# Seven PSUM banks as one pool, projections normalised on GpSimd, VectorE's chains as single steps and full-array matmuls, in a fused attention and int8 feed-forward kernel

## The chip, the core and the metric

The kernel runs on one core of one Trainium2 chip. The metric is the device time of one execution in microseconds, the median of three runs. TensorE multiplies matrices and writes PSUM; VectorE and ScalarE read PSUM and write SBUF; GpSimd works on SBUF alone; SyncE issues most DMAs.

## The reference

Cut and condensed. Input x is (4, 512, 256) in bfloat16: 16 tiles of 128 tokens. There are 16 query heads and 4 key/value groups of width 16.

```python
q, k, v = x @ Wq + bq, x @ Wk + bk, x @ Wv + bv      # then rotary embedding of q and k
attn = einsum('bikgd,bjkd->bkgij', qg, k) * scale     # causal mask, softmax over j in fp32
out  = einsum('bkgij,bjkd->bikgd', p, v) @ Wo
x = layernorm(x + out)
scale8 = max(absmax(x), 1e-7) / 127; q8 = clip(round(x / scale8), -128, 127)
ffn  = (q8 @ weight.T) * scale8 * w_scale + bias      # as float16
x = layernorm(x + ffn)
```

## The kernel before

The 16 token tiles run through one long pipeline. Every engine has its own list of steps, written out by hand as words such as `F36` or `W7` (table `ORDER`), and works through it strictly in turn; semaphores tie the lists together. The letters used below are these.

- `P` projects a tile to q, k, v: two matmuls of 384 columns (L800) and a third that adds the bias (L803), whose operands `ones` and `bqkv` have one row. ScalarE copies the result out (`p`, L534), GpSimd or VectorE rotates it (`R`), `T` transposes it (L812), ScalarE copies that out (`t`, L538).
- `F`, a front: raw scores of 128 rows against all keys so far (L831) plus the causal mask (L832), only to find each row's maximum. VectorE takes the maxima (`X`, L647, a TENSOR_REDUCE of `front_ps`). There are 176 fronts. Where two fronts of one row block lie in neighbouring banks, one `X` reads both: `reduces()` makes 137 `X` of the 176 fronts, 39 of them pairs.
- `K` on GpSimd splits the maxima into a high and a low part, `G` transposes them (L837, an output of 32 rows), `f` copies them out and a DMA (`g`) writes them as rows of the queries, so that the score matmul subtracts them.
- `S`, a score (L771 for the diagonal block, L774 otherwise), `E` on ScalarE, its exponential (L528), `W`, its product with v (L792); 160 of each. `r` and `N` divide by the sums.
- The dense part runs over nine groups of tiles, seven of two tiles and two of one: `U` transposes the attention output, `M` multiplies by Wo and adds x, `s` takes mean and variance (BN_STATS and BN_AGGR), `m` on GpSimd makes the reciprocal root, `a` normalises, `B` makes the absolute maximum (L683), the scale (L688) and its reciprocal (L693), `Q` on GpSimd and `q` quantise, `D` and `d` transpose, `L` and `l` multiply and scale, `H` adds bias and x, `Z` is the second statistics, `z` its root, `Y` the second normalisation and `O` the store. For the last three groups (`FAST`) VectorE does `a`, `H` and `Y`; for the first six ScalarE does `a` (L553, straight from PSUM) and GpSimd `H` and `Y`.

PSUM has eight banks: two for scores (`SCORE_RING`), three for fronts (`FRONT_RING`), one for `P`, `T` and `G` (`side_ps`), one for the dense part and `P1` to `P3` (`dense_ps`), one for `W` (`mix_ps`). A score waits until the exponential two before it is done, a front until the `X` that read its bank is done:

```python
need(pe, probs_ok, u + 1 - SCORE_RING)
...
pe.wait_ge(max_ok, REDUCE_OF[u - FRONT_RING] + 1)
```

A dense step waits in the same way for the step before it in `dense_ps`; `M` holds that bank until `a` has read it.

Inside one step VectorE waits for itself, since each part reads what the last one wrote:

```python
dve.tensor_reduce(amax[:, part], x1[:, part, :], AX.X, ALU.max, apply_absolute_value=True).then_inc(amax_ok, len(ms))
...
dve.wait_ge(amax_ok, done)
dve.tensor_scalar(qsc[:, part], amax[:, part], Q_EPS, 1.0 / 127.0, ALU.max, ALU.mult).then_inc(qsc_ok, len(ms))
dve.wait_ge(qsc_ok, done - before)
...
dve.reciprocal(qrec[:, part], qsc[:, part]).then_inc(qrec_ok, len(ms))
```

The statistics steps `s` and `Z` do the same: BN_STATS of each tile, a wait for them, a one-element MEMSET (`fence`), BN_AGGR of each tile.

## Time and profile before

| | |
|---|---|
| time, median of 3 runs (lowest to highest) | 157.56 us (157.41 to 159.85) |
| span of the profiled execution | 156.1 us |
| TensorE, busy | 134.8 us, 86% |
| VectorE, busy | 138.1 us, 89% |
| ScalarE, busy | 123.6 us, 79% |
| GpSimd, busy | 92.5 us, 59% |
| granted TensorE clock | 1.00 up to 140 us, 0.54 after |

Each of the three times is an execution's own time, from start to end; the span of the profiled one runs from its first to its last instruction, so the median stands 1.5 us above it for what lies around the instructions. A busy engine is one with an instruction in flight; instructions on one engine overlap, so a record that starts before the one ahead of it has ended means that the engine did not wait.

### The profile page before, as it was taken

To read this page: it belongs to the slowest core of one execution; us is meant where nothing else is said; L and a number is where in the kernel's file an instruction comes from. 1 tells how busy PE (TensorE), PEld (TensorE's weight loads), DVE (VectorE), ACT (ScalarE), POOL (GpSimd) and SP (SyncE) were. 2 spreads that over 40 slices of the span, in tenths; PEclk is the share of its full clock that TensorE was granted. 3 is DMA by queue.
4 is the path that set the end of the run, shared out by engine and by line. 5 is a ranking of instruction groups with operands and counts; after the bars stand their busy time and mean duration, and the time that the engine had idled before them with its cause. 6 is when DMAs were issued, how large, how long until landed. Compare 5 with 4: busy or idle time off the path is not lost.

```text
span 156.1 us, 4891 instructions
## 1 busy us (share of the span) xinstructions
PE 134.8 (86%) x1700; PEld 89.7 (57%) x1704; DVE 138.1 (89%) x335; ACT 123.6 (79%) x244; POOL 92.5 (59%) x204
## 2 busy tenths in 40 slices
PE   7778999999999999999999999899999898973320
PEld 6243755746676866656576786575786555551000
DVE  3469889998899999999999999999999997988893
ACT  3364689999798999997999999899999899970000
POOL 1079947228536933888196889280797647670922
PEclk9999999999999999999999999999999999996555
DMA  4899000000000000100000000000001221200113
GB/s 149 270 399 361 22 11 6 19 17 11 19 19 4 0 4 12 29 19 5 4 19 4 19 16 7 4 2 21 4 21 22 85 74 67 71 2 0 67 67 134
DMA packets 10233, 8.15 MB, mean 52 GB/s; under 512 B 6113, under 2 KB 9442, under 8 KB 10082
## 3 DMA queue, kind: packets, MB, share of 16 engines
q1 hardware_dynamic: 9922, 7.41, 14.9%
q10 hardware_dynamic: 288, 0.43, 0.8%
q8 instruction: 14, 0.23, 0.6%
q14 instruction: 9, 0.07, 0.2%
HBM read 4.56 MB, written 2.10 MB: 43 GB/s over the span
## 4 chain that ended last, share of the span: by engine, by line
PE 54%; DVE 34%; issue 4%; ACT 3%; DMA 2%; POOLq 0%; POOL 0%; DVEq 0%; ACTq 0%
DVE nmax L647 16%; PE front_ps L831 15%; PE score_ps L774 9%; PE score_ps L771 6%; PE mix_ps L792 5%; DVE stat L601 4%; PE side_ps L812 3%; PE side_ps L800 3%; PE dense_ps L870 2%; DMA xt<-in_xT 2%; DVE amax L683 2%; DVE fo L719 2%; PE side_ps L803 2%; ACT prob L528 2%; PE front_ps L832 2%
## 5 line engine op out<-in xcount | busy, mean ns | idle before, releaser
L528 ACT ACTIVATE prob<-score_ps 128x512 bf16<-128x512 f32 x160 | 89.8, 605 | 7.1 <-PE score_ps L774 3.3
L647 DVE TENSOR_REDUCE nmax<-front_ps 128x1 f32<-128x320 f32 (+21 forms) x137 | 88.1, 678 | 5.6 <-PE front_ps L832 3.9
L831 PE MATMUL front_ps<-qkA 128*128 128x384 bf16 (+9 forms) x172 | 50.9, 329 | 2.3 <-DVE nmax L647 1.9
L774 PE MATMUL score_ps<-qkA 128*128 128x512 bf16 x96 | 35.3, 381 | 1.3 <-ACT prob L528 0.5
L792 PEld LDWEIGHTS mix_ps<-qkv,prob 128*128 128x128 bf16 x640 | 27.1, 96 | 8.8 <-issue 0.9
L832 PE MATMUL front_ps<-tab 128*128 128x32 bf16 (+2 forms) x176 | 31.9, 184 | 0.3
L792 PE MATMUL mix_ps<-qkv,prob 128*128 128x17 bf16 x640 | 31.7, 171 | 0.3 <-DVE att L663 0.3
L771 PE MATMUL score_ps<-qkA,kD 128*128 128x128 bf16 x256 | 24.3, 219 | 1.3 <-ACT prob L528 1.2
L831 PEld LDWEIGHTS front_ps<-qkA 128*128 128x128 bf16 x176 | 17.0, 96 | 11.7 <-issue 5.3
L832 PEld LDWEIGHTS front_ps<-tab 128*128 128x128 bf16 x176 | 17.0, 97 | 2.6
L538 ACT ACTIVATE qkA<-side_ps 128x1024 bf16<-128x1024 bf16 x16 | 16.6, 1040 | 2.3 <-PE side_ps L812 2.2
L771 PEld LDWEIGHTS score_ps<-qkA,kD 128*128 128x128 bf16 x256 | 15.3, 97 | 5.1 <-ACT prob L528 3.4
L449 POOL TENSOR_TENSOR rot<-qkv,tab 128x320 bf16<-128x320 bf16 x14 | 10.4, 746 | 10.9 <-DVE roped L632 7.3
L774 PEld LDWEIGHTS score_ps<-qkA 128*128 128x128 bf16 x96 | 8.9, 96 | 7.1 <-ACT prob L528 3.1
L431 POOL TENSOR_TENSOR rstd<-vare,mhalf 128x2 f32<-128x2 f32 (+1 forms) x18 | 12.1, 674 | 0.6
L453 POOL TENSOR_TENSOR rot<-qkv,tab 128x160 bf16<-128x160 bf16 x28 | 12.2, 456 | 0.0
L468 POOL TENSOR_TENSOR att<-mixs,rden 128x256 bf16<-128x256 f32 x13 | 8.0, 621 | 7.0 <-DVE rden L655 7.0
L427 POOL TENSOR_TENSOR vare<-mom,epsc 128x2 f32<-128x2 f32 (+1 forms) x18 | 3.6, 199 | 12.6 <-DVE mom L605 12.6
L505 POOL TENSOR_TENSOR f<-fo,bfc 128x512 f16<-128x512 f32 x6 | 7.6, 1269 | 5.6 <-DVE fo L719 5.6
L473 POOL TENSOR_TENSOR nmax<-nmax 128x16 bf16<-128x16 f32 x16 | 3.5, 221 | 11.4 <-DVE nmax L647 11.4
L491 POOL TENSOR_SCALAR ratio<-x,qrec 128x256 bf16<-128x256 bf16 x12 | 5.6, 480 | 7.7 <-DVE qrec L693 7.7
L534 ACT ACTIVATE qkv<-side_ps 128x384 bf16<-128x384 f32 x13 | 6.4, 496 | 4.4 <-PE side_ps L803 4.4
(73 smaller groups left out, 194.9 us busy)
## 6 DMA issues: line engine op xcount, KB each, us to landing
out<-fo SPq DMA_DIRECT2D x7, 256.0 KB, 2.1
kD<-in_own SPq DMA_DIRECT2D x3, 512.0 KB, 7.6
xres<-in_x SPq DMA_DIRECT2D x1, 1024.0 KB, 9.3
kD<-qkA SPq DMA_DIRECT2D x64, 16.0 KB, 1.9
xt<-in_xT SPq DMA_DIRECT2D x1, 768.0 KB, 6.9
qkA<-peakT SPq DMA_DIRECT2D x32, 4.0 KB
xt<-in_xT SPq DMA_DIRECT2D x2, 128.0 KB, 3.8
out<-fo SPq DMA_DIRECT2D x2, 128.0 KB, 2.1
```

The lines of the kernel that those rows point to most:

```text
L431: pool.tensor_tensor(root[:, part], var_eps[:, part], mhalf[:, two], ALU.pow).then_inc(rooted, len(ms))
L449: pool.tensor_tensor(r1, a, cosr[:, i:i + 1, :].unsqueeze(1).broadcast_to([128, GROUPS, GH + 1, DH]), ALU.mult).then_inc(cos_ok, 1)
L453: pool.tensor_tensor(r2[:, :, :, to], a[:, :, :, of], sinr[:, i:i + 1, to].unsqueeze(1).broadcast_to([128, GROUPS, GH + 1, DH // 2]), ALU. ...
L468: pool.tensor_tensor(att[:, u, :].rearrange("p (h d) -> p h d", d=DH), shares[:, :, 0:DH], rden[:, u % SUMS_RING, :].unsqueeze(2).broadcas ...
L528: act.activation(prob[:, u % PROB_RING, :].rearrange("p (h t c) -> p t h c", h=GH, c=SUB), score_ps[u % SCORE_RING][:, :].rearrange("p (t ...
L538: act.activation(qkA[:, u // TILES, :, TOK * (u % TILES):TOK * (u % TILES + 1)], side_half.rearrange("p (b c) -> p b c", c=TOK), ACT.Copy) ...
L647: dve.tensor_reduce(to, src, AX.X, ALU.max, negate=True).then_inc(max_ok, 1)
L771: mm = pe.matmul(score_ps[u % SCORE_RING][:, TOK * t:TOK * (t + 1)], kD[:, tile % OWN_RING, g, t, :], qkA[:, n, t, TOK * i:TOK * (i + 1)], ...
L774: mm = pe.matmul(score_ps[u % SCORE_RING][:, :].rearrange("p (t c) -> p t c", c=TOK), qkA[:, n, GH + g, TOK * j:TOK * (j + 1)], qkA[:, n, ...
L792: mm = pe.matmul(mixed[:, GH * g + h, :], pr[:, h, :], qkv[:, tile - tile % TILES + j, g, VAT:VAT + VA], start=(j == 0 and g == 0 and h == ...
L831: pe.matmul(bank, queries, qkA[:, n, GH + g:GH + g + fit, 0:wide], start=True, stop=False)
L832: mm = pe.matmul(bank[:, :, wide - SUB:wide], sel, tri.unsqueeze(1).broadcast_to([128, fit, SUB]), start=False, stop=True)
```

## The change

- The seven banks other than `mix_ps` become one pool, `pool_ps`. Each TensorE step that fills a bank carries its bank in the table (`F36.0` is front 36 in bank 0). It waits until the step that held this bank before is emptied, by ScalarE (`act_free`) or VectorE (`dve_free`).
- Every front has its own `X`: 176 instead of 137. The table allows pairs (`XX`), but has none.
- For the first six groups ScalarE copies `M` out whole (`m`, six copies of 512 columns into `xs`), VectorE takes the statistics from `xs`, and GpSimd normalises (`a`, twelve TENSOR_SCALARs). ScalarE's twelve `a` go. GpSimd's product `shift` (mean times root) goes too: both normalisations add the negative mean first.
- `s`, `B` and `Z` are taken apart into `s v`, `B C c` and `Z V`, each a step of its own in the list. The `fence` MEMSETs go.
- `ones` and `bqkv` get 128 rows, zero below the first, and the maxima get 128 columns, so that L803 and L837 fill the whole array. GpSimd clears these at the start, and SyncE's issue of the bias waits for it.
- All five lists are in a new order.

```diff
-SCORE_RING = 2
-FRONT_RING = 3
+POOL_BANKS = 7
+PRE_RING = 4
...
+        def wait_bank(pe, step):
+            if step in HELD:
+                engine, place = emptied(HELD[step])
+                pe.wait_ge(act_free if engine == "act" else dve_free, place + 1)
...
-        bqkv = sb("bqkv", [1, PC], bf16)
-        ones = sb("ones", [1, 128], bf16)
+        bqkv = sb("bqkv", [128, PC], bf16)
+        ones = sb("ones", [128, 128], bf16)
...
-                    pe.transpose(side_half[0:GROUPS * SUBS * 2, 0:TOK],
-                                 nmax[:, u, :, :].rearrange("p g t -> p (g t)").bitcast(bf16), ident).then_inc(side_full, 1)
+                    pe.transpose(bank((kind, u), half=True)[:, 0:TOK],
+                                 nmax[:, u, :, :, :].rearrange("p a g t -> p (a g t)").bitcast(bf16), ident).then_inc(filled, 1)
...
-                elif kind == "a":
-                    ms, part, done = tiles_of(u)
-                    act.wait_ge(shift_ok, 2 * done)
-                    for m in ms:
-                        one = act.activation(x1[:, m, :], dense_ps[:, (m - ms[0]) * HID:(m - ms[0] + 1) * HID], ACT.Identity,
-                                             bias=shift[:, m:m + 1], scale=rstd[:, m:m + 1])
+                elif kind == "m":
+                    wait_full(act, ("M", u))
+                    need(act, x1_ok, done - PRE_RING)
+                    at = ms[0] % PRE_RING
+                    act.activation(xs[:, at:at + len(ms), :], bank(("M", u))[:, 0:HID * len(ms)].rearrange("p (m c) -> p m c", c=HID),
+                                   ACT.Copy).then_inc(act_free, 1)
...
+                    for m in ms:
+                        pool.tensor_scalar(x1[:, m, :], xs[:, m % PRE_RING, :], nmean[:, m:m + 1], rstd[:, m:m + 1], ALU.add, ALU.mult)\
+                            .then_inc(x1_ok, 1)
...
+                elif kind == "v":
+                    ms, part, done = tiles_of(u)
+                    dve.wait_ge(stat_ok, done)
+                    for m in ms:
+                        dve.bn_aggr(mom[:, m, :], stat[:, m, :]).then_inc(mom_ok, 1)
...
+                elif kind == "C":
+                    ms, part, done = tiles_of(u)
+                    dve.wait_ge(amax_ok, done)
+                    dve.tensor_scalar(qsc[:, part], amax[:, part], Q_EPS, 1.0 / 127.0, ALU.max, ALU.mult)\
+                        .then_inc(qsc_ok, len(ms))
+                elif kind == "c":
+                    ms, part, done = tiles_of(u)
+                    dve.wait_ge(qsc_ok, done)
+                    dve.reciprocal(qrec[:, part], qsc[:, part]).then_inc(qrec_ok, len(ms))
...
-        B1 X80 X81 X82 q1 X83 X84 d1 X85 Z0 X86 l1 X87 X88 s2 X89 X90 r6 X91 X92 X93 B2 X94 X95 q2 X96 X97 d2 X98 r7 X99 l2
...
+        s2 X102 v2 q1 X103 X104 X105 d1 X106 X107 r6 B2 X108 C2 l1 c2 X109 X110 X111 X112 q2 X113 X114 X115 X116 X117 d2 Z1
```

VectorE around the quantisation of group 2 before: `amax`, `qsc`, `qrec` are the three parts of `B2`, a reduce into `128x2` of this stretch is a pair of fronts, one into `128x1` a single front.

```order
L605 BN_AGGR mom<-stat 128x2 x2
L647 TENSOR_REDUCE nmax<-front_ps 128x1 x2
L655 RECIPROCAL rden<-mixs 128x16
L647 TENSOR_REDUCE nmax<-front_ps 128x1
L647 TENSOR_REDUCE nmax<-front_ps 128x2
L647 TENSOR_REDUCE nmax<-front_ps 128x1
L683 TENSOR_REDUCE amax<-x 128x2
L688 TENSOR_SCALAR qsc<-amax 128x2
L693 RECIPROCAL qrec<-qsc 128x2
L647 TENSOR_REDUCE nmax<-front_ps 128x2
```

And VectorE around the same `B2` now.

```order
L679 TENSOR_SCALAR q8T<-pool_ps 128x512
L608 TENSOR_REDUCE nmax<-pool_ps 128x1 x2
L616 RECIPROCAL rden<-mixs 128x16
L652 TENSOR_REDUCE amax<-x 128x2
L608 TENSOR_REDUCE nmax<-pool_ps 128x1
L657 TENSOR_SCALAR qsc<-amax 128x2
L688 SCALAR_TENSOR_TENSOR fo<-pool_ps,qsc,wsc 128x256 x2
L662 RECIPROCAL qrec<-qsc 128x2
L608 TENSOR_REDUCE nmax<-pool_ps 128x1 x4
```

The three parts no longer stand in a row: a reduce, then group 1's two scalings, stand between them; and the pairs are gone.

TensorE near the end before, from the fifth-last score on (L774 is score 155, the L771 are the last four, L861 is `D6`, L870 is `L6`).

```order
L774 MATMUL score_ps<-qkA 128x512
L771 MATMUL score_ps<-qkA,kD 128x128 x4
L792 MATMUL mix_ps<-qkv,prob 128x17 x8
L771 MATMUL score_ps<-qkA,kD 128x128 x4
L792 MATMUL mix_ps<-qkv,prob 128x17 x4
L861 MATMUL dense_ps<-tab,q 128x128 x4
L771 MATMUL score_ps<-qkA,kD 128x128 x8
L870 MATMUL dense_ps<-wf,q8T 128x256 x4
```

TensorE now, shortly after the last front (L798 is `G15`, L823 is `D4`, L804 is `U7`, L833 is `L4`, L815 and L817 are `M7`, L745 are scores 144 to 148, the next L823 is `D5`).

```order
L798 MATMUL pool_ps<-tab,nmax 128x128
L823 MATMUL pool_ps<-tab,q 128x128 x4
L762 MATMUL mix_ps<-qkv,prob 128x17 x4
L804 MATMUL pool_ps<-tab,att 128x128 x2
L833 MATMUL pool_ps<-wf,q8T 128x256 x4
L815 MATMUL pool_ps<-xres,tab 128x256
L817 MATMUL pool_ps<-wo,attT 128x256 x2
L745 MATMUL pool_ps<-qkA 128x512 x5
L823 MATMUL pool_ps<-tab,q 128x128 x4
```

`D4` stood before front 165 and `L4` before front 167; both now stand after the last front, 175, ahead of sixteen scores. `D6` stood ahead of two scores and now stands ahead of eight.

## Rows read from the trace of the kernel before

**Rows 1.** Page, part 1: busy time and share of each engine.

```profile
PE 134.8 (86%) x1700; PEld 89.7 (57%) x1704; DVE 138.1 (89%) x335; ACT 123.6 (79%) x244; POOL 92.5 (59%) x204
```

**Rows 2.** Page, part 4: the chain that ended last, by engine.

```profile
PE 54%; DVE 34%; issue 4%; ACT 3%; DMA 2%; POOLq 0%; POOL 0%; DVEq 0%; ACTq 0%
```

**Rows 3.** Stretches: length, busy PE, PEld, DVE, ACT, POOL; clock, DMA share, GB/s.

```profile
9.40:124.80 115.40, 111.30 (x1458) 75.61 (x1460) 109.37 (x233) 104.78 (x209) 75.60 (x160) 1.00 0.12 35
124.80:141.10 16.30, 13.54 (x187) 9.02 (x184) 14.18 (x51) 14.41 (x29) 9.90 (x23) 1.00 0.16 52
141.10:156.10 15.00, 3.20 (x13) 0.94 (x13) 10.86 (x37) 0.38 (x1) 5.42 (x12) 0.51 0.20 70
```

**Rows 4.** VectorE's costliest group, 9.4 to 124.8 us: busy, mean ns, idle before.

```profile
L647 DVE TENSOR_REDUCE nmax<-front_ps 128x1 f32<-128x320 f32 (+21 forms) x137 | 88.1, 678 | 5.6 <-PE front_ps L832 3.9
```

**Rows 5.** Reduces by form: single fronts, and pairs of the same.

```profile
L647 DVE TENSOR_REDUCE nmax<-front_ps 128x1 f32<-128x512 f32 x8 | 5.5, 684 | 0.1
...
L647 DVE TENSOR_REDUCE nmax<-front_ps 128x2 f32<-128x1024 f32 x4 | 4.9, 1223 | 0.0
...
L647 DVE TENSOR_REDUCE nmax<-front_ps 128x1 f32<-128x352 f32 x8 | 4.1, 515 | 0.1
...
L647 DVE TENSOR_REDUCE nmax<-front_ps 128x2 f32<-128x704 f32 x4 | 3.6, 888 | 0.1
```

**Rows 6.** Timeline of VectorE: one quantisation step and one statistics step.

```profile
82.61 0.69 DVE L683 TENSOR_REDUCE amax<-x 128x2 f32<-128x512 bf16 x1
83.40 0.17 DVE L688 TENSOR_SCALAR qsc<-amax 128x2 bf16<-128x2 f32 x1
83.68 0.17 DVE L693 RECIPROCAL qrec<-qsc 128x2 f32<-128x2 bf16 x1
83.76 1.60 DVE L647 TENSOR_REDUCE nmax<-front_ps 128x2 f32<-128x896 f32 x2
...
92.03 0.76 DVE L601 BATCH_NORM_STATS2 stat<-dense_ps 128x6 f32<-128x256 f32 x2
92.83 0.18 DVE L605 BATCH_NORM_AGGREGATE mom<-stat 128x2 f32<-128x6 f32 x1
```

**Rows 7.** Timeline of TensorE around a bias matmul (start, duration).

```profile
60.72 0.49 PE L800 MATMUL side_ps<-wqkv,xt 128*128 128x384 bf16 x2
61.14 0.33 PE L803 MATMUL side_ps<-bqkv,ones 1*128 1x384 bf16 x1
61.41 0.34 PE L831 MATMUL front_ps<-qkA 128*128 128x384 bf16 x1
61.58 0.22 PE L832 MATMUL front_ps<-tab 128*128 128x128 bf16 x1
```

**Rows 8.** Timeline of TensorE around a transposition of the maxima.

```profile
64.14 0.19 PE L832 MATMUL front_ps<-tab 128*128 128x64 bf16 x1
64.26 0.23 PE L837 MATMUL side_ps<-tab,nmax 128*32 128x128 bf16 x1
64.42 0.34 PE L831 MATMUL front_ps<-qkA 128*128 128x384 bf16 x1
```

**Rows 9.** Timeline: a VectorE scale beside a GpSimd sum.

```profile
133.14 1.27 POOL L505 TENSOR_TENSOR f<-fo,bfc 128x512 f16<-128x512 f32 x1 [1.40 <-DVE fo L719]
133.66 0.78 DVE L688 TENSOR_SCALAR qsc<-amax 128x2 bf16<-128x2 f32 x1
```

**Rows 10.** Timeline of VectorE between the last group's `q` and `d`.

```profile
147.05 0.23 DVE L705 TENSOR_SCALAR q<-ratio 128x256 bf16<-128x256 bf16 x1
147.53 0.48 DVE L719 SCALAR_TENSOR_TENSOR fo<-dense_ps,qsc,wsc 128x256 f32<-128x256 f32 x1 [0.25 <-PE dense_ps L870]
...
149.03 0.28 DVE L710 TENSOR_SCALAR q8T<-dense_ps 128x256 bf16<-128x256 bf16 x1
```

**Rows 11.** Groups by form: ScalarE's normalisation of one tile, GpSimd's scaling of one.

```profile
L553 ACT ACTIVATE x<-dense_ps,shift,rstd 128x256 bf16<-128x256 f32 x12 | 6.2, 573 | 0.0
...
L491 POOL TENSOR_SCALAR ratio<-x,qrec 128x256 bf16<-128x256 bf16 x12 | 5.6, 480 | 7.7 <-DVE qrec L693 7.7
```

More of the change, by code:

```diff
@@ L68 @@
 FRONTS = [unit for u in range(ALL) for unit in front_units(u)]
-def reduces():
-    out, k = [], 0
-    while k < len(FRONTS):
-        u, t, g, fit, wide = FRONTS[k]
-        pair = (MERGE and fit * wide >= 250 and k % FRONT_RING < FRONT_RING - 1 and g + 2 * fit <= GROUPS
-                and (not out or out[-1][1] == 1) and all(FRONTS[j][:2] != (u, t) for j, n in out[-2:] if n == 2))
-        out.append((k, 2 if pair else 1))
-        k += out[-1][1]
-    return out
-REDUCES = reduces()
-REDUCE_OF = {k + a: x for x, (k, n) in enumerate(REDUCES) for a in range(n)}
-LAST_REDUCE = {FRONTS[k][0]: x for x, (k, n) in enumerate(REDUCES)}
 FIRST_SCORE = {u: SCORES.index((u, 0, 0)) for u in range(ALL)}
-LAST_SCORE = {u: SCORES.index((u, u % TILES, GROUPS - 1)) for u in range(ALL)}
+LAST_SCORE = {u: SCORES.index((u, TILE[u] % TILES, GROUPS - 1)) for u in range(ALL)}
 FAST = range(len(DENSE) - FAST_GROUPS, len(DENSE))
@@ L738, in _ @@
                         dve.wait_ge(h2_ok, done)
-                    statistics(u, stat2, mom2, [h2[:, m, :] for m in ms], stat2_ok, mom2_ok)
+                    for m in ms:
+                        dve.bn_stats(stat2[:, m, :], h2[:, m, :]).then_inc(stat2_ok, 1)
+                elif kind == "V":
+                    ms, part, done = tiles_of(u)
+                    dve.wait_ge(stat2_ok, done)
+                    for m in ms:
+                        dve.bn_aggr(mom2[:, m, :], stat2[:, m, :]).then_inc(mom2_ok, 1)
                 elif kind == "Y":
@@ L754, in _ @@
             for kind, u in steps("tensor"):
-                for _ in range(KEEP_WARM.get((kind, u), 0)):
-                    pe.matmul(front_ps[:, 0:TOK], heat[:, :], heat[:, :], start=True, stop=True)
-                if in_dense((kind, u)):
-                    need(pe, dense_free, dense_at(kind, u))
-                elif kind in "PTG":
-                    need(pe, side_free, side_at(kind, u))
+                if kind != "W":
+                    wait_bank(pe, (kind, u))
+                    filled, _ = full((kind, u))
                 if kind == "S":
                     tile, j, g = SCORES[u]
-                    n, i = tile // TILES, tile % TILES
-                    need(pe, probs_ok, u + 1 - SCORE_RING)
+                    n, i = TILE[tile] // TILES, TILE[tile] % TILES
                     if u == FIRST_SCORE[tile]:
                         pe.wait_ge(peak_in[i], 32 * (n + 1))
-                    if FOLD and j == i:
+                    if j == i:
                         if g == 0:
@@ L775, in _ @@
                                        qkA[:, n, GH + g, TOK * j:TOK * (j + 1)],
-                                       qkA[:, n, 0:SUBS, TOK * i:TOK * (i + 1)], start=True, stop=j < i)
-                    if j == i and not FOLD:
-                        mm = pe.matmul(score_ps[u % SCORE_RING][:, :], ident, causal, start=False, stop=True)
-                    mm.then_inc(scored, 1)
+                                       qkA[:, n, 0:SUBS, TOK * i:TOK * (i + 1)], start=True, stop=True)
+                    mm.then_inc(filled, 1)
@@ L834, in _ @@
-                    mm.then_inc(fronted, 1)
+                    n, i = TILE[tile] // TILES, TILE[tile] % TILES
+                    wait_emptied(pe, ("T", TILE[tile]))
+                    to = bank((kind, u))[:, 0:fit * wide].rearrange("p (e w) -> p e w", w=wide)
+                    queries = qkA[:, n, t, TOK * i:TOK * (i + 1)]
+                    pe.matmul(to, queries, qkA[:, n, GH + g:GH + g + fit, 0:wide], start=True, stop=False)
+                    mm = pe.matmul(to[:, :, wide - SUB:wide], sel, tri.unsqueeze(1).broadcast_to([128, fit, SUB]),
+                                   start=False, stop=True)
```

515 lines of the change are left out of this document (232 added, 283 removed).

## Prediction

> **What bounds the kernel now.** I read the page's busy shares first, then the stretches, then single rows. No engine is alone at the top: VectorE is busy 89% of the span, TensorE 86%, ScalarE 79% [rows 1], and the chain that ended last runs 54% on TensorE and 34% on VectorE [rows 2]. So the work passes from one to the other, and each waits a little, often. The stretches show where [rows 3]: from the first reduce to the last (9.4 to 124.8 us, 115.4 us) VectorE is busy for 109.4 and TensorE for 111.3; then 16.3 us in which the last scores and the dense chains of the last groups end; then 15.0 us of one chain of the last tile, in which VectorE works 10.9 and TensorE 3.2. In the first stretch VectorE's costliest group is the reduce, 88.1 us of 109.4, and it is also where VectorE stands idle, 5.6 us [rows 4]. A second kind of waiting hides in the records: where VectorE runs freely, a record starts some 0.09 us before the last one ends (the reciprocal at 83.68 lasts 0.17, the reduce behind it starts at 83.76), and where it waits for itself there is a gap [rows 6]. The 137 reduces last 137 x 0.678 = 92.9 us and are busy 88.1, so they overlap each other by 4.8 us where 137 x 0.09 = 12 would be possible; part of the missing 7.2 lies against other steps. I take half of it as hidden waits, so 9.2 us of waits stand before reduces, between the visible 5.6 and 5.6 + 7.2 = 12.8. TensorE's granted clock is 1.00, its upper level of 2.4 GHz, up to the last chain [rows 3], so the clock has nothing to give in the long stretch.
>
> **The change part by part.** The sum is made on the span of 156.1 us; the median is 1.5 us above it.
>
> Term 1, pairs taken apart. VectorE gets 39 more reduces. Two singles of 352 last 2 x 515 = 1030 ns, their pair 888; two of 512 last 1368, their pair 1223 [rows 5]: 143 ns more by the records. One of the two starts overlaps by some 90 ns [rows 6], which leaves about 55 ns. 39 x 0.055 = 2.1 us, all of it on VectorE's path. Ends: 0, since a pair must wait for two fronts and frees two banks at once, and 39 x 0.143 = 5.6. I take +2.1.
>
> Term 2, chains taken apart. In the quantisation the maximum starts at 82.61, the scale at 83.40, the reciprocal at 83.68 [rows 6]. Back to back the 0.69 record would let the scale start after 0.60 instead of 0.79, and the 0.17 record the reciprocal after 0.08 instead of 0.28: 0.39 us of waiting per group, and five groups lie in the stretch: 1.9. In the statistics two BN_STATS start at 92.03, last 0.76 and BN_AGGR starts at 92.83, a gap of 0.04 in place of an overlap of 0.09: 0.13 us, nine times (six `s`, three `Z`): 1.2. The `fence` hides behind BN_AGGR and gives nothing. Now a reduce or a dense step stands in each place. I take -3.1; ends 0 (the reduce put between waits for its own front) and -3.1.
>
> Term 3, waits before reduces. Two things feed it. First TensorE itself: the two projection matmuls of 384 columns start at 60.72, the bias at 61.14, the next at 61.41, and a full-array matmul of 384 columns gives way after 0.17 (61.41 to 61.58) [rows 7]. Three should take 0.51 and take 0.69: 0.18 us lost at the one-row matmul, half ahead of it, half behind. At the transposition of the maxima, 64 columns hold TensorE for 0.12 and the 128 columns behind them for 0.16 [rows 8]; at 0.17 for 384 these would be 0.03 and 0.06: 0.19 lost. In the stretch lie twelve `P` and fifteen `G`: 2.2 + 2.9 = 5.1 us that TensorE gets back if the full array does away with it. Second the banks: counted from the tables, a front may be written 2.8 reduces ahead on average before and 3.8 now, a score exactly 2 exponentials ahead before and 3.4 now, and `M` no longer keeps its bank until a normalisation is through. Ends: 0 and 9.2. TensorE has 111.3 of 115.4 us filled and keeps some 106 of them, so the waits can't vanish; I take half, -4.6.
>
> Here the Trainium skill speaks against the padding. "TensorE: Matmul & The Clock Gate", section "Why this matters for your kernels", says that a single matmul over 32 rows takes the same time as one over 128, and its section "LDWEIGHTS (loading the stationary operand)" that the time of a load goes by its columns, not its rows; by that, filling the array gives nothing and the time is the first rival's. The trace agrees as to the records themselves, which last 0.33 and 0.34, and disagrees as to the starts beside them, which come late; I go by the starts.
>
> Term 4, work that changes sides of the last reduce. `q`, `d` and `l` of group 4 move behind it, `Z` of group 3 moves ahead of it. By the same kinds of durations these are some 1.4 and 0.8 us, so -0.6 here and +0.6 in the tail.
>
> Term 5, the tail (31.3 us from the last reduce). Up to the last attention division (141.1) VectorE is busy 14.2 of 16.3 us [rows 3]: it gains four statistics gaps and three quantisation chains, 0.5 + 1.2 = 1.7, and loses 0.6. ScalarE is busy 14.4 of 16.3 there, so the exponentials could set a floor of their own; more scores in flight lower it. Behind it, the last `q` ends at 147.28 and `d` starts at 149.03, since three steps of group 7 (scaling, bias, sum, from 147.53) stand between [rows 10]; the new list puts two normalisations there (`Y6`) and the three steps earlier, under the last group's wait for GpSimd: I take half of the 1.75 us, -0.9. Against it, the chain of group 4 now stands on TensorE ahead of sixteen scores, as `D6` does ahead of eight. 1.7 - 0.6 + 0.9: I take -2.0; ends +2 (third rival) and -4.
>
> At nothing: GpSimd gets twelve normalisations (480 ns for the nearest row [rows 11], 5.8 us) and loses twelve small products; it is busy 75.6 of 115.4 us [rows 3], and of its steps `K` releases scores: by the tables eleven or more fronts lie between a tile's last front and its first score (none for the last tile, whose `K` stands behind `a5`, which by the list starts three reduces, some 2 us, before `K` could, and lasts about as long). If that cover were gone, each of six `a` would hold `K` and TensorE up by about 1 us. ScalarE loses twelve activations of 573 ns [rows 11] and gains six copies of twice the columns; it is not the bound. GpSimd's new MEMSETs and VectorE's third one lie in the first microseconds, in which both wait for inputs.
>
> GpSimd can also hold VectorE: a scale of 0.17 us lasted 0.78 while a GpSimd sum ran from 133.14 to 134.41, and ended with it [rows 9]. Eighteen such short steps (scale and `q`) meet 5.8 us more of GpSimd in 115, with half a 0.48 us step to wait: 18 x 0.05 x 0.24 = 0.2 us, too little for a term.
>
> Sum: +2.1 - 3.1 - 4.6 - 0.6 - 2.0 = -8.2; 156.1 - 8.2 = 147.9 us of span, and 1.5 more: **149.4 us**.
>
> **The rivals.** First, the padding gives nothing and TensorE, 111.3 of 115.4 us busy, stays the bound: term 3 is near zero. For it: the one-row record lasts no longer than the full one (0.33 and 0.34 [rows 7]), so the late starts beside it could have another cause, such as a wait for the bias's own operands. Against it: they come late at the transposition too, which has other operands [rows 8]. 149.4 + 4.6 = 154.0. This is what the page cited above would have.
>
> Second, the end on the other side: more and smaller reduces, each with a wait of its own. VectorE is the engine with the most work, and gets 39 instructions more; if term 1 is at its record price (+5.6), the steps put into the chains wait for their own fronts (term 2 at 0), and each new reduce brings the mean wait of the old ones (9.2 / 137 = 0.07, x 39 = +2.7) while the tail stays, it is 157.6 + 5.6 + 2.7 - 0.6 + 0.6 = 165.9. It decides if reduces still overlap no better than now. For it: 88.1 of 109.4 us are reduces. Against it: overlap is the rule where the front lies ready, and TensorE gets 5 us and two more banks to have it ready.
>
> Third, the tail gives it back: sixteen scores wait behind `D4`, `L4`, `U7` and `M7`, and these behind VectorE. Then what the chains gain goes into waits for TensorE at each transposition, VectorE's 1.4 us of group 4 come on top, and two more hand-overs of 0.25 (the idle time before 147.53 [rows 10]): term 5 is +2, the time 153.4. For it: sixteen exponentials take 8 us (29 activations in 14.4 [rows 3]), and the last chain starts only behind them. Against it: VectorE reaches `d4` early in its list, some 3 us behind the last reduce.
>
> Fourth, half and half: pairs at +5.6, waits -2, tail 0: 157.6 + 5.6 - 3.1 - 2 - 0.6 + 0.6 = 158.1, no change that can be told. Fifth, more than I take: term 3 at -8 and the tail at -4: 144.0.
>
> **How the numbers follow.** A measurement of this kernel can tell about 2%, 3.2 us, from no change, so faster means under 154.4. Chances: the forecast and what lies around it, 147 to 152, 0.54; the first rival 0.12 (a third of it beyond the bound); the third 0.09; the fifth 0.10; the fourth 0.10; the second 0.05. Faster 0.54 + 0.08 + 0.09 + 0.10 = 0.81, same 0.04 + 0.10 = 0.14, slower 0.05. The range reaches from the fifth to just above the first, 144.0 to 155.0, and leaves out the fourth, the second and the lower half of the fifth, 0.20.
>
> **What would show it.** In the changed kernel's profile: starts after the bias matmul and after `G` 0.17 and 0.06 apart (term 3's first half); 176 reduces whose idle time is under 3 us and whose last one starts near 117; no gap of 0.1 us before `qsc`, `qrec` and BN_AGGR; the last attention division 14 to 15 us after the last reduce and the last `d` about 0.7 us after the last `q`. It is wrong if reduces wait as long as before, if GpSimd's `K` or `a` stand last in waits, or if exponentials thin out behind `D4`.

## The result, and the profile after

The changed kernel takes 148.9 us (median of 4 runs, 148.1 to 149.7); the kernel before, run beside it, 158.4. The ratio is 0.942, with a 95% interval of 0.935 to 0.949: faster, by some 9 us. The forecast was 149.4. Executions that took over 1.5% longer than the fastest of the same kernel are left out of every ratio in this text; that is four of the six without the padding, two of the six with glued chains, and at most one of any other variant.

The profiled execution of the changed kernel took 148.1 us, its span is 146.3. Busy shares and the chain that ended last, by engine (they answer to [rows 1, 2]):

```profile
PE 125.4 (86%) x1704; PEld 89.5 (61%) x1704; DVE 133.5 (91%) x357; ACT 116.4 (80%) x238; POOL 97.9 (67%) x206
...
PE 52%; DVE 36%; issue 4%; ACT 2%; POOL 2%; DMA 1%; POOLq 0%; SPq 0%; DVEq 0%
```

The same three stretches as [rows 3], from the first reduce to the end of the last, from there to the last attention division, and the last chain; the columns are the same:

```profile
9.09:118.50 109.41, 105.72 (x1483) 76.17 (x1482) 106.31 (x262) 101.07 (x210) 79.31 (x165) 1.00 0.15 44
118.50:133.05 14.55, 10.43 (x158) 7.49 (x156) 13.88 (x45) 10.10 (x22) 10.55 (x18) 1.00 0.01 2
133.05:146.30 13.25, 2.24 (x13) 0.80 (x13) 9.51 (x33) 0.38 (x1) 5.48 (x14) 0.58 0.24 79
```

The long stretch is 6.0 us shorter (115.4 to 109.4), the next 1.75 (16.3 to 14.55), the last chain 1.75 (15.0 to 13.25); the head gives 0.3. In the long stretch TensorE has 25 matmuls more in its records and is busy 5.6 us less. VectorE has 29 instructions more and is busy 3.1 us less.

VectorE's costliest group, which answers to [rows 4]:

```profile
L608 DVE TENSOR_REDUCE nmax<-pool_ps 128x1 f32<-128x288 f32 (+15 forms) x176 | 87.9, 556 | 4.0 <-PE pool_ps L791 3.7
```

176 reduces are busy for 87.9 us, where 137 were for 88.1. They last 176 x 0.556 = 97.9 us, so they overlap by 10.0, where it was 4.8. If one counts, reduce by reduce, how much later it starts than 0.085 us before the end of the record ahead, 9.3 us of waits stand before the reduces of the kernel before, in 48 places, and 5.2 now, in 16.

One quantisation step of VectorE in the timeline (start, duration), as in [rows 6]:

```profile
64.49 0.68 DVE L652 TENSOR_REDUCE amax<-x 128x2 f32<-128x512 bf16 x1
65.08 0.68 DVE L608 TENSOR_REDUCE nmax<-pool_ps 128x2 f32<-128x512 f32 x1
65.68 0.16 DVE L657 TENSOR_SCALAR qsc<-amax 128x2 bf16<-128x2 f32 x1
65.75 0.45 DVE L608 TENSOR_REDUCE nmax<-pool_ps 128x1 f32<-128x288 f32 x1
66.11 0.15 DVE L662 RECIPROCAL qrec<-qsc 128x2 f32<-128x2 bf16 x1
66.18 0.43 DVE L608 TENSOR_REDUCE nmax<-pool_ps 128x1 f32<-128x288 f32 x1
```

Each record starts before the one ahead of it has ended; the gaps of [rows 6] are gone. TensorE around a transposition of the maxima and around a bias matmul, as in [rows 7, 8]:

```profile
61.82 0.38 PE L742 MATMUL pool_ps<-qkA,kD 128*128 128x128 bf16 x4
62.04 0.22 PE L798 MATMUL pool_ps<-tab,nmax 128*128 128x128 bf16 x1
62.10 0.45 PE L762 MATMUL mix_ps<-qkv,prob 128*128 128x17 bf16 x12
...
67.31 0.49 PE L769 MATMUL pool_ps<-wqkv,xt 128*128 128x384 bf16 x2
67.64 0.33 PE L772 MATMUL pool_ps<-bqkv,ones 128*128 128x384 bf16 x1
67.80 0.30 PE L790 MATMUL pool_ps<-qkA 128*128 128x320 bf16 x1
```

Two projections of 384 columns hold TensorE for 0.33 us, the bias for 0.16, where it was 0.42 and 0.27; the transposition gives way after 0.06, where it was 0.16.

### The profile page after: what moved, and what is told of

The parts are those of the page before. It is cut to its first block, busy times and chain, and to the rows that moved or that the text cites. A ratio compares the mean times of both kernels' runs of the same rounds, so it can differ in the third digit from the quotient of the medians.

```text
span 146.3 us, 4935 instructions
## 1 busy us (share of the span) xinstructions
PE 125.4 (86%) x1704; PEld 89.5 (61%) x1704; DVE 133.5 (91%) x357; ACT 116.4 (80%) x238; POOL 97.9 (67%) x206
## 4 chain that ended last, share of the span: by engine, by line
PE 52%; DVE 36%; issue 4%; ACT 2%; POOL 2%; DMA 1%; POOLq 0%; SPq 0%; DVEq 0%
DVE nmax L608 15%; PE pool_ps L790 14%; PE pool_ps L745 10%; PE mix_ps L762 6%; PE pool_ps L742 6%; PE pool_ps L782 4%; DVE fo L688 3%; DVE stat L709 3%; PE pool_ps L769 3%; PE mix_ps L726 2%; PE pool_ps L791 2%; DVE amax L652 2%; DVE stat L631 2%; DVE q L674 2%; PE pool_ps L817 2%
## 5 line engine op out<-in xcount | busy, mean ns | idle before, releaser
L608 DVE TENSOR_REDUCE nmax<-pool_ps 128x1 f32<-128x288 f32 (+15 forms) x176 | 87.9, 556 | 4.0 <-PE pool_ps L791 3.7
L519 ACT ACTIVATE prob<-pool_ps 128x512 bf16<-128x512 f32 x160 | 82.2, 648 | 4.9 <-PE pool_ps L745 3.6
L790 PE MATMUL pool_ps<-qkA 128*128 128x384 bf16 (+9 forms) x176 | 50.1, 330 | 0.3 <-ACT qkA L528 0.2
L745 PE MATMUL pool_ps<-qkA 128*128 128x512 bf16 x96 | 29.9, 378 | 2.6 <-DMA qkA<-peakT 1.8
L791 PE MATMUL pool_ps<-tab 128*128 128x32 bf16 (+2 forms) x176 | 31.8, 184 | 0.0
L790 PEld LDWEIGHTS pool_ps<-qkA 128*128 128x128 bf16 x176 | 16.9, 96 | 9.0 <-ACT prob L519 0.8
L742 PE MATMUL pool_ps<-qkA,kD 128*128 128x128 bf16 x256 | 21.3, 219 | 1.0 <-DVE nmax L608 1.0
L791 PEld LDWEIGHTS pool_ps<-tab 128*128 128x128 bf16 x176 | 17.0, 97 | 2.4
L528 ACT ACTIVATE qkA<-pool_ps 128x1024 bf16<-128x1024 bf16 x16 | 16.4, 1041 | 2.6 <-PE pool_ps L782 2.5
L742 PEld LDWEIGHTS pool_ps<-qkA,kD 128*128 128x128 bf16 x256 | 15.2, 97 | 3.5 <-DVE nmax L608 1.2
L745 PEld LDWEIGHTS pool_ps<-qkA 128*128 128x128 bf16 x96 | 8.3, 96 | 7.7 <-DVE nmax L608 2.6
```

The costliest lines, as they stand in the source:

```text
L519: act.activation(prob[:, u % PROB_RING, :].rearrange("p (h t c) -> p t h c", h=GH, c=SUB), bank(("S", u)).rearrange("p (t h c) -> p t h c" ...
L528: act.activation(qkA[:, u // TILES, :, TOK * (u % TILES):TOK * (u % TILES + 1)], bank(("T", u), half=True).rearrange("p (b c) -> p b c", c ...
L608: dve.tensor_reduce(to, src, AX.X, ALU.max, negate=True).then_inc(dve_free, 1)
L742: mm = pe.matmul(bank((kind, u))[:, TOK * t:TOK * (t + 1)], kD[:, tile % OWN_RING, g, t, :], qkA[:, n, t, TOK * i:TOK * (i + 1)], start=Tr ...
L745: mm = pe.matmul(bank((kind, u)).rearrange("p (t c) -> p t c", c=TOK), qkA[:, n, GH + g, TOK * j:TOK * (j + 1)], qkA[:, n, 0:SUBS, TOK * i ...
L790: pe.matmul(to, queries, qkA[:, n, GH + g:GH + g + fit, 0:wide], start=True, stop=False)
```

## The experiments

Each kernel below was timed against the kernel before on its own chip; the numbers that count are the ratios, with their 95% intervals. 0.01 of a ratio is 1.6 us.

### The changed kernel again

> The changed kernel as it is, a control for the other runs of this chip: 148.9 us, 0.94 of the kernel before. Both theories expect the same.

Ratio 0.940 (0.936 to 0.945), 148.4 us. This is the measure for every variant of the changed kernel below.

### The padding, both ways

```diff
-  pe.matmul(bank((kind, u))[:, 0:PC], ones[:, :], bqkv[:, :], start=False, stop=True)
+  pe.matmul(bank((kind, u))[:, 0:PC], ones[0:1, :], bqkv[0:1, :], start=False, stop=True)
...
-  pe.transpose(bank((kind, u), half=True)[:, 0:TOK], nmax[:, u, :, :, :] ...
+  pe.transpose(bank((kind, u), half=True)[0:GROUPS * SUBS * 2, 0:TOK], nmax[:, u, 0, :, :] ...
```

> The changed kernel with the padding alone undone: the bias matmul multiplies one row again, the transposition of the maxima gives 32 rows again. My theory (a matmul that fills only part of the array costs the ones beside it some 0.18 us): TensorE loses 0.18 us at each of twelve projections and 0.19 at each of fifteen transpositions in the long stretch, 5.1 us; TensorE is short there, so most of it comes back as waits before reduces: 2 to 4.5 us more than the control, 151 to 153.5. Rival (the padding gives nothing, the late starts had another cause): within 0.7 us of the control, and the starts after the bias matmul stay 0.17 us apart.

Ratio 0.957 (0.948 to 0.966): 0.0163 more than the control, 2.6 us (by the two intervals some 1 to 4). The timeline of TensorE shows the lost time come back, around a bias matmul of one row:

```profile
71.71 0.48 PE L769 MATMUL pool_ps<-wqkv,xt 128*128 128x384 bf16 x2
72.12 0.33 PE L772 MATMUL pool_ps<-bqkv,ones 1*128 1x384 bf16 x1
72.39 0.50 PE L769 MATMUL pool_ps<-wqkv,xt 128*128 128x384 bf16 x2
```

Three matmuls take 0.68 (71.71 to 72.39), where three full ones take 0.49. The record of the one-row matmul is as long as that of the full one; the starts beside it are late.

The same edit the other way round, on the kernel before:

```diff
-  bqkv = sb("bqkv", [1, PC], bf16)
-  ones = sb("ones", [1, 128], bf16)
-  nmax = sb("nmax", [128, ALL, GROUPS, SUBS], fp32)
+  bqkv = sb("bqkv", [128, PC], bf16)
+  ones = sb("ones", [128, 128], bf16)
+  nmax = sb("nmax", [128, ALL, 4, GROUPS, SUBS], fp32)
```

> The kernel before with the padding alone: bias matmul and transposition of the maxima over the full array, orders, banks and pairs as before. My theory (each partial matmul costs the ones beside it 0.18 us, and TensorE is short in the long stretch): 5.1 us of TensorE come free, and about half of it shows, as the 2.6 us did that the changed kernel lost without it: 1.5 to 3.5 us less than the kernel before. Rival (the padding pays only where the orders leave TensorE as the bound): within 0.8 us of the kernel before.

Ratio 0.983 (0.977 to 0.990): 2.7 us less than the kernel before. It lies in the long stretch, which is 112.8 us here (9.69 to 122.53) and 115.4 before; the waits before reduces, counted as above, are 7.2 us here and 9.3 before. The padding is worth 2.6 to 2.7 us under either set of orders, and the first rival falls.

### One reduce per front, in the kernel before

```diff
-MERGE = True
+MERGE = False
...
-  ... X21 X22 X23 r0 X24 ...
+  ... X28 X29 X30 r0 X31 ...      (an X that was a pair becomes two)
```

> The kernel before with a reduce of its own for each of the 176 fronts, all else as before. My theory (term 1): 39 more reduces at 0.055 us on VectorE's path, 2.1 us more than before, between 0 and 5.6. Rival (a pair waits for two fronts and holds two banks, which costs more than the longer records): 0 to 2 us less than before.

Ratio 0.996 (0.992 to 1.000): 0.7 us less, between 1.3 less and nothing. The reduces of this kernel:

```profile
L651 DVE TENSOR_REDUCE nmax<-front_ps 128x1 f32<-128x288 f32 (+15 forms) x176 | 89.2, 558 | 6.5 <-PE front_ps L836 5.7
```

VectorE is busy with them 1.1 us longer than with 137 (89.2 against 88.1 [rows 4]), not 2.1 or 5.6, and the kernel is not slower. The rival was nearer than my term.

### The chains glued together again

```diff
-  X57 X58 X59 s0 X60 v0 X61 ... X68 B0 X69 C0 X70 c0 X71
+  X57 X58 X59 s0 v0 X60 X61 ... X68 B0 C0 c0 X69 X70 X71      (so in all nine groups)
```

> The changed kernel with VectorE's chains glued together again: BN_AGGR stands right behind its BN_STATS, scale and reciprocal right behind their maximum, in all nine groups. My theory (term 2: each gap is VectorE time on the path): five quantisations at 0.39 us and nine statistics at 0.13 in the stretch, 3.1 us, and 1.7 in the tail: 3 to 4.8 us more than the control, 152 to 153.7. Rival (the gaps overlap waits that come anyway): 0 to 1 us more than the control.

Ratio 0.966 (0.959 to 0.973): 4.1 us more than the control, as my theory had it. But the place is another. From the first reduce to the end of the last this kernel needs 110.2 us (9.48 to 119.70), the control 109.3 (9.08 to 118.36): 0.9 us. The reduces' idle time falls from 3.9 us to 2.7, so a part of the gaps only takes the place of waits for fronts. The rest is behind the last reduce: from there to the end it is 31.3 us here, 27.9 in the control. VectorE, TensorE and ScalarE there, in the timeline:

```profile
125.94 0.77 DVE L660 TENSOR_SCALAR qsc<-amax 128x2 bf16<-128x2 f32 x1
126.81 0.17 DVE L665 RECIPROCAL qrec<-qsc 128x2 f32<-128x2 bf16 x1
126.91 1.21 DVE L677 TENSOR_SCALAR q<-ratio 128x512 bf16<-128x512 bf16 x1
...
124.58 1.24 PE L748 MATMUL pool_ps<-qkA 128*128 128x512 bf16 x5
128.27 0.38 PE L826 MATMUL pool_ps<-tab,q 128*128 128x128 bf16 x4 [2.45 <-DVE q L677]
...
129.00 1.08 ACT L522 ACTIVATE prob<-pool_ps 128x512 bf16<-128x512 f32 x2 [1.45 <-PE pool_ps L748]
```

`D5` (L826) stands in TensorE's list ahead of eleven scores. VectorE comes to `q5` (L677) at 126.91, in the control at 123.98. Of these 2.9 us, 1.3 are the later end of the reduces, and 1.15 lie between the maximum `B6` and `q5` (125.16 to 126.91, in the control 123.38 to 123.98): gluing also puts the scale and the reciprocal of group 6, the first two lines above, ahead of `q5`. So this run prices the gaps together with the steps that they displace. `D5` waits 2.45 us for it, the scores stand behind `D5`, and ScalarE runs dry. The last sixteen exponentials need 11.3 us (124.99 to 136.24), in the control 8.1 (123.67 to 131.73). TensorE's granted clock is 0.50, its lower level of 1.2 GHz, from 129.21 to 132.62, so a part of this may be the clock's. This is the mechanism of my third rival, with `D5` in place of `D4`.

### The old limits on the pool

```diff
                 if kind == "S":
+                    if u >= 2:
+                        wait_emptied(pe, ("S", u - 2))
...
+                    if u >= 3:
+                        wait_emptied(pe, ("F", u - 3))
```

> The changed kernel with the old limits put back on its pool of banks: a score waits until the exponential two before it is done, a front until the reduce three before it is done; banks and orders stay. My theory (the deeper run-ahead feeds part of the 4.6 us of waits that I take away, and thins out the exponentials at the end): 1.5 to 4 us more than the control, 150.4 to 152.9, with exponentials in the last scores 0.54 us apart in place of 0.48. Rival (the banks give nothing, since the new orders and the padding carry it): within 0.7 us of the control.

Ratio 1.150 (1.142 to 1.157): 33 us more than the control. Neither theory came near. The waits of VectorE, TensorE and what they wait for (sum, times, longest):

```profile
DVE nmax L608 <- PE pool_ps L795: 24.7, 29, 1.8
...
PE pool_ps L747 <- ACT prob L519: 8.5, 18, 1.0
PE pool_ps L744 <- ACT prob L519: 5.0, 14, 0.6
```

The new orders set scores and fronts in bursts (up to five scores in a row, where it was three at most). With two scores in flight a burst holds TensorE until ScalarE has worked it off, the fronts behind it are late, and VectorE stands idle for them 29 times. So the run says that the new orders can't do without the pool; what the pool gives by itself it doesn't say.

### The old orders in the new code, with and without the pool

For that the old lists were put into the changed code: each pair of reduces as two, chain parts in a row, `m` behind `M` in ScalarE's list, `a` behind `m` in GpSimd's. First with the old roles of the banks:

```diff
-  P0.0 P1.1 P2.2 P3.3 T0.4 T1.5 F0.6 F1.0 F2.1 F3.2
+  P0.5 P1.6 P2.6 T0.5 P3.6 F0.2 T1.5 F1.3 F2.4 F3.2
```

> The changed code (one reduce per front, normalisation on GpSimd, padding) with the old orders and the old roles of the banks: scores in two, fronts in three, one for P, T and G, one for the dense part; the parts of a chain stand in a row. My theory (terms 1 and 3a alone are in): 2.1 - 2.6 = -0.5 against the kernel before, 155 to 159.5. Rival (the code's edits, not banks and orders, carry the gain): under 153.

Ratio 1.009 (1.005 to 1.014): 1.5 us slower than the kernel before, a little outside my range. Then with the pool:

> The kernel of the run before this one with its banks alone changed: the seven as one pool, each step in the bank that was emptied longest ago by the trace of the kernel before. My theory (half of the waits before reduces went through padding and banks): 1 to 2.5 us less than with the old roles. Rival one (banks alone give nothing under the old orders, which were laid out for two and three): within 0.8 us of it. Rival two (the pool carries the change, the orders little): 5 us less or more.

Ratio 1.003 (0.999 to 1.007): 1.1 us less than with the old roles (by the two intervals 0.2 to 2.0). The banks alone give about that under the old orders. Padding and single reduces together should have given 0.983 x 0.996 = 0.979, if they add; the old-role run is 0.030 above it, 4.8 us. No run takes these 4.8 us apart, but a group of VectorE in it shows a new wait that is long enough for most of them:

```profile
L632 DVE BATCH_NORM_STATS2 stat<-xs 128x6 f32<-128x256 f32 x12 | 4.5, 419 | 3.6 <-ACT xs L545 3.6
```

The statistics now read ScalarE's copy of `M`, and the old list of VectorE has them right behind `M`: six waits, 3.6 us. In the changed kernel, whose list has them later, the control shows 0.2 us in the same group. I had put ScalarE's copy at nothing; it is at nothing only where the list leaves room for it. The run with the pool also shows that fewer waits before the reduces are not yet a gain: counted as above they are 4.3 us there, less than the 5.2 of the changed kernel, and it is no faster than the kernel before. Counted for every step of VectorE from the first reduce to the end of the last, the waits are 14.0 us in the kernel before, 12.4 in this run and 5.8 in the changed kernel.

### Local edits to the old order

By then the pieces seemed to add up: the new orders are worth 0.9404 - 1.0025 = -0.062, 9.8 us, of which the chains 4.1 and the copy 3.3 (by the records of the run with the pool) to 4.4 (with the overlap that is lost, as I took it then; counted as above it is 3.8). So both were mended in the old VectorE list alone:

```diff
-  X42 X43 X44 ... X58 s0 v0 X59 X60 X61 ... X71 B0 C0 c0 X72 X73
+  X42 X43 X44 ... X58 X59 X60 X61 s0 X62 v0 ... X71 B0 X72 C0 X73 c0
```

> The old orders on the pool of banks with two local edits to VectorE's list alone: the parts of every chain stand apart with one other step between where there is one, and the statistics of the first six groups stand three steps later, so that ScalarE's copy of M is ready. My theory now (padding 2.6, unpairing 0.6, banks 1.0, chains 4.1 us gained, and a wait of 4.4 us for the copy that the new orders hide; these add up to the change but for about a microsecond): 158.9 - 4 - 3 to 4.4 = 150.4 to 152. Rival (the gain lies in the new orders as a whole, in which fronts and scores come in bursts, and local edits bring little): 154.5 to 157.

Ratio 1.075 (1.067 to 1.083): 11 us slower than without the edits. My theory falls, and the rival was too mild. The timeline around one group, GpSimd, TensorE and VectorE:

```profile
65.52 0.20 POOL L427 TENSOR_TENSOR vare<-mom,epsc 128x2 f32<-128x2 f32 x1 [3.27 <-DVE mom L637]
...
71.09 0.58 PE L805 MATMUL pool_ps<-tab,att 128*128 128x128 bf16 x4 [3.02 <-POOL att L462]
...
72.14 1.27 DVE L675 TENSOR_SCALAR q<-ratio 128x512 bf16<-128x512 bf16 x1 [1.99 <-POOL ratio L486]
```

GpSimd's list has the root (`m1`, L427) early; the statistics came later, so GpSimd waited 3.27 us at `m1`, and a normalisation, a rotation, a division (`N5`, L462) and a scaling (L486) stood behind it. For the division TensorE waited 3.02 at `U2`, for the scaling VectorE 1.99 at `q1`. A step that is moved in one list pulls on every list in which something waits for it. The clock has a part in it, too: in this execution it fell to 0.50 four times between 69.97 and 141.65 us, for 20.5 us in all, the first time (busy times of the five engines and clock as in [rows 3]) in TensorE's wait for the division; in the run without the edits it is 1.00 up to 140.9.

```profile
69.97:76.80 6.83, 5.71 (x53) 4.12 (x54) 4.50 (x10) 3.18 (x6) 4.45 (x7) 0.50 0.01 2
```

What of the 11 us is waiting and what the lower clock was not separated. These edits don't bring what the new orders give beside chains and copy; how that divides stays open.

### GpSimd's cover

```diff
+  for m in ms:
+      pool.tensor_scalar(spare[:, m % 2, :], xs[:, m % PRE_RING, :], nmean ..., rstd ..., ALU.add, ALU.mult)
   for m in ms:
       pool.tensor_scalar(x1[:, m, :], xs[:, m % PRE_RING, :], nmean ..., rstd ..., ALU.add, ALU.mult)
```

> The changed kernel in which GpSimd makes each of its twelve normalisations twice, the first time into a spare tile: 5.8 us more of GpSimd work ahead of the same steps. My theory (GpSimd's work is at nothing: it is busy two thirds of the span, and its steps have time): under 0.7 us more than the changed kernel. Rival (the cover is thin, the splits of the maxima and the scalings behind a normalisation hold up TensorE and VectorE): 2 to 5 us more.

Ratio 0.971 (0.964 to 0.978): 4.9 us more than the control, for twelve records of 0.55 us, 6.6 us of work (I had reckoned with 0.48 and 5.8). VectorE's waits:

```profile
DVE amax L655 <- POOL x L481: 4.0, 6, 0.9
```

All six `B` wait for their `a`, where in the control none does. GpSimd is idle a third of the span, but each `B` stands in VectorE's list close behind the point where its normalisation is ready: of the 1.1 us by which a group's two normalisations come later, 0.67 are waited for on average. The long stretch gets 2.8 us longer (112.1 for 109.3). Another 2.2 lie behind it: `G15` waits 0.81 us there for GpSimd's split of the last maxima, and the granted clock is 0.50 from 124.34 to 131.17.

### The end of the kernel

In the changed kernel ScalarE has one small copy to make between 120.3 and 124.1 us, while the last tile's maxima go by way of GpSimd, TensorE, ScalarE and a DMA to score 144, which waits 0.87 us for the DMA in the profile. First this way was shortened:

```diff
-  (gpsimd) m5 a5 K15     (tensor) S143.5 W140 W141 W142 G15.0     (scalar) E141 E142 E143 f15
+  (vector) X175 K15      (tensor) S143.5 G15.0 W140 W141 W142     (scalar) E141 f15 E142 E143
```

> The changed kernel with the last tile's maxima handed on earlier: VectorE makes the split K15 itself right behind the last reduce, instead of GpSimd behind a normalisation; the transposition stands right behind score 143, its copy two exponentials earlier. My theory (from 120.3 to 124.1 us ScalarE waits 3.4 us for score 144, which waits for that chain and its DMA, not for D4 to M7): score 144 starts 0.7 to 1 us earlier, the sixteen exponentials too, and 0.3 to 0.9 us of it reaches the end: 147.6 to 148.2. Rival (the third of the prediction: the scores wait behind D4, L4, U7 and M7, and VectorE is full there): score 144 starts within 0.3 us of where it does, and the time stays within 0.3 us.

Ratio 0.944 (0.939 to 0.950), no change. The DMA is issued 0.66 us earlier than in the control (119.32 against 119.98), but exponential 144 starts at 123.64, in the control at 123.67. ScalarE's copy of the maxima, VectorE at its division and TensorE here:

```profile
119.02 0.27 ACT L533 ACTIVATE peakT<-pool_ps 32x128 bf16<-32x128 bf16 x1 [0.25 <-PE pool_ps L799]
...
120.67 0.26 DVE L623 RECIPROCAL rden<-mix_ps 128x16 f32<-128x16 f32 x1 [0.47 <-PE mix_ps L763]
...
121.53 0.27 PE L805 MATMUL pool_ps<-tab,att 128*128 128x128 bf16 x2 [0.97 <-DVE att L625]
121.94 0.60 PE L834 MATMUL pool_ps<-wf,q8T 128*128 128x256 bf16 x4
122.37 0.38 PE L816 MATMUL pool_ps<-xres,tab 128*128 128x256 bf16 x1
122.55 0.63 PE L818 MATMUL pool_ps<-wo,attT 128*128 128x256 bf16 x2
122.98 2.34 PE L746 MATMUL pool_ps<-qkA 128*128 128x512 bf16 x5
```

The scores start right behind `M7`, without a wait for the DMA, and `U7` ahead of it waits for VectorE's division. So the rival holds as soon as the DMA is early: then `U7`, `L4` and `M7` are what score 144 waits for. The edit itself made `U7` late: the copy now stands ahead of the last two exponentials of its batch of scores and waits 0.25 us for the transposition; the product behind them comes later, the division waits 0.47 us for it and starts at 120.67, in the control at 120.17, and `U7` at 121.53 in place of 121.04. Score 144 in the profile of the changed kernel, and in the control:

```profile
123.66 1.24 PE L745 MATMUL pool_ps<-qkA 128*128 128x512 bf16 x5 [0.87 <-DMA qkA<-peakT]
...
123.04 2.12 PE L745 MATMUL pool_ps<-qkA 128*128 128x512 bf16 x5
```

In the control it does not wait for the DMA either: its clock is 0.50 from 121.44 to 124.85, `L4` and `M7` are slow (1.01 and 0.64 us, 0.60 and 0.38 in the first profile, where the clock is 1.00), and the score follows them. The two executions took the same time, 148.1 us, so neither that wait nor the slower matmuls reached the end. Then `M7` and a second thing were moved:

```diff
-  (tensor) L4.6 M7.4 S144.5 S145.0 S146.1    (vector) H6 q7 N15 d7
+  (tensor) L4.6 S144.5 S145.0 M7.4 S146.1    (vector) q7 N15 H6 d7
```

> The changed kernel with three edits of order at the end: the last tile's maxima handed on earlier as in the run before, the product M7 behind score 145 instead of ahead of score 144, and VectorE's two sums of group 6 (H6) behind the last attention division instead of ahead of it. My theory (M7 is what score 144 waited for once the maxima were early; and what ends at 133.0 us is VectorE's list, in which H6 takes 1.4 us ahead of the division while the last exponentials are through at 131.7): sixteen exponentials start 0.5 to 0.8 us earlier, the division 0.7 to 1.4 us, and the time is 147.0 to 147.9. Rival (VectorE has no idle time in the last 13 us, so H6 is only paid later, behind the division): within 0.5 us of the changed kernel.

Ratio 0.938 (0.930 to 0.946), against 0.940: no difference that can be told. The last division starts at 133.12, in the control at 133.04. VectorE reached it early and waited, since the exponentials were no earlier; and `H6` was paid behind it, as the rival had it. VectorE at the division before, and ScalarE from the third of the sixteen exponentials on, show why the exponentials were not earlier:

```profile
120.96 0.26 DVE L623 RECIPROCAL rden<-mix_ps 128x16 f32<-128x16 f32 x1 [0.48 <-PE mix_ps L763]
...
125.19 7.22 ACT L520 ACTIVATE prob<-pool_ps 128x512 bf16<-128x512 f32 x14 [0.40 <-PE pool_ps L746]
```

The division waits for the same late product, 0.48 us; with reduces that end 0.3 us later, `U7` starts at 121.83, 0.79 us later than in the control, which is what `M7` gave: score 144 starts at 123.03, in the control at 123.04. The third exponential then waits 0.40 us for score 146, which now stands behind `M7`. The clock fell in both (`L4` takes 1.01 us in both), so it doesn't make the difference. No version tried here beats the changed kernel.

## Why the prediction was right, point by point

**The bound.** Two engines that wait for each other a little, often: the profile after has the same shape, with little more than half of the waits before reduces (5.2 us for 9.3). One of the signs named for it missed: the reduces' idle time is 4.0 us, where I had said under 3.

**Term 1, pairs taken apart, +2.1: too high, probably in sign too.** It measured -0.7 (-1.3 to 0) under the old orders; under the new ones it was not measured. The step that failed is the price of 0.055 us per reduce on VectorE's path: the records cost 1.1 us in all, and a front of its own reduce is taken, and its bank freed, earlier, which I had named only as a reason for the lower end of 0. That this is the reason was not shown by itself.

**Term 2, chains taken apart: the size holds, the place does not.** 3.1 in the stretch and 1.7 in the tail were forecast, 4.8 together; gluing costs 4.1. But 0.9 of it lies in the stretch, where gaps and waits for fronts cover each other, and most of the rest behind the last reduce, by way of `q5`, `D5` and the scores behind it, in a run that also sets two steps ahead of `q5`.

**Term 3, waits before reduces, -4.6: about right.** The waits counted above fell from 9.3 to 5.2 us, by 4.1, which alone proves little, since the old orders on the pool have 4.3 of them. In time, padding and banks give 2.7 and 1.1. The padding's part is shown both ways, 2.6 and 2.7 us of time for 5.1 us of TensorE, so half came through, as I took it. The Trainium skill ("TensorE: Matmul & The Clock Gate", section "Why this matters for your kernels") has a matmul over 32 rows take the time of one over 128; the records here agree (0.33 us each), the starts beside them and the ratios do not. The banks' part is 1.1 us under the old orders; under the new ones it can't be told apart from them. (The 2.8 of the run-ahead before was counted in fronts; in reduces, as it is called there, the tables give 2.3. The sum doesn't use it.)

**Term 4** was not measured by itself. The trace has group 4's `q`, `d` and `l` behind the last reduce as forecast.

**Term 5, the tail, -2.0: too small, -3.5.** Ahead of the last division it is -1.75 for -1.1, behind it -1.75 for -0.9. The last `q` and `d` came as forecast, and the gap between them, 1.75 us in [rows 10], is 0.57:

```profile
138.84 0.25 DVE L674 TENSOR_SCALAR q<-ratio 128x256 bf16<-128x256 bf16 x1
139.01 0.74 DVE L719 TENSOR_SCALAR fo<-h,mom,rstd 128x256 f32<-128x256 f32 x2
139.66 0.28 DVE L679 TENSOR_SCALAR q8T<-pool_ps 128x256 bf16<-128x256 bf16 x1
```

That is 1.2 of it where I took 0.9; the other 0.55 of the last chain was not traced. Ahead of the last division the sixteen scores do stand behind `D4` to `M7` (and in this profile wait 0.87 us more for the DMA), and ScalarE is idle for 3.4 us, but their exponentials then run at 0.48 us each without a break, since every later `q` is early enough. With glued chains, where `q5` is not, 3.4 of the 3.5 us of the tail are lost again.

```profile
121.67 0.38 ACT L536 ACTIVATE attT<-pool_ps 128x256 bf16<-128x256 bf16 x1 [1.40 <-PE pool_ps L804]
124.08 4.51 ACT L519 ACTIVATE prob<-pool_ps 128x512 bf16<-128x512 f32 x9 [2.02 <-PE pool_ps L745]
```

**At nothing: half right.** In the changed kernel nothing in the long stretch waits for GpSimd's normalisations, and ScalarE's copy costs 0.2 us. But both are so by the new lists alone: under the old ones the copy costs 3.6 us, and GpSimd has no time to spare at `B`. I had looked for the price at `K` and TensorE (six times 1 us); the size was near (4.9 us), the place was mostly VectorE, with one wait at `K` in the tail (0.81 us). The 0.2 us for GpSimd holding VectorE was too low: `q` went from 403 to 541 ns a step, 9 x 0.14 = 1.2 us, `qsc` from 293 to 225, 9 x 0.07 = 0.6 back.

**What the sum left out.** I priced edits; the orders had no price beside terms 4 and 5. Put into the old orders, the edits are worth nothing (1.003): padding, pairs and banks give 4.5 us (2.7, 0.7, 1.1), and what is left over, 4.8 us the other way, I put down to the hand-over through ScalarE and GpSimd, of which 3.6 is seen as a wait. The new orders give 9.8: the run with the old ones on the pool and the changed kernel differ in lists and banks alone. That the sum came out is so because the gain of the chains, which needs the new orders, was in it, and because the copy's cost and the orders' cure for it were both left out. It is also luck: in the long stretch, -6.2 forecast and -6.0 measured, pairs (-0.7 for +2.1) and chains (-0.9 for -3.1) miss by 2.8 one way and 2.2 the other, and the tail's 1.5 too little stands against term 3's 0.8 too much.

**The rivals.** The first falls by the padding runs, the second by the single reduces. The third did not come about, but its mechanism is real: one late `q` brought it about in the run with glued chains.

## What to carry to other kernels

Fill the array in small matmuls that stand between full ones: here a one-row bias and a 32-row transposition cost some 0.2 us each in the starts of their neighbours, which their own records don't show. In a kernel whose engines work through fixed lists, an edit's price depends on where the lists put it: ask of each moved or added step who stands behind the one that waits for it, and change all lists together. Spare time of an engine in the page is no cover; here the cover was the time between its result and the step that needs it.
